# Decoder layer on eight cores: the feed-forward's output product in rounded parts, its expert sums on VectorE alone

**Profile.** How to read it: one execution, slowest core, us unless ns; L and a number is a source line. 1 busy time by engine, 2 the same in 40 slices (tenths; PEclk the granted TensorE clock), 3 DMA queues, 4 the chain that set the end, 5 groups by cost and what they waited for, 6 DMA issues and landing times. The chain is left out here.

```text
span 1027.9 us, 15783 instructions; the slowest of 8 cores (1013.7 to 1027.9 us)
## 1 busy us (share of the span) xinstructions
PE 882.3 (86%) x6220; PEld 542.1 (53%) x6220; DVE 615.0 (60%) x983; ACT 357.0 (35%) x624; POOL 368.2 (36%) x213
## 2 busy tenths in 40 slices
PE   4999997788888888989999897999827856999997
PEld 3777886555555434444444443443215644666664
DVE  6433202788888529275777676785134639987871
ACT  2232322334333202104655444555611232333331
POOL 3121112454545216403665355547624111222120
PEclk9999998799999989999999888999957987888899
DMA  8011003700100053705405106000049269999801
GB/s 209 32 62 41 21 1 75 235 3 33 33 23 23 33 143 112 195 0 147 102 2 119 27 2 134 12 12 12 11 109 339 98 226 339 346 336 349 337 1 41
DMA packets 32361, 112.41 MB, mean 109 GB/s; under 512 B 7520, under 2 KB 9952, under 8 KB 30240
## 3 DMA queue, kind: packets, MB, share of 16 engines
q1 hardware_dynamic: 32288, 111.40, 34.9%
HBM read 97.63 MB, written 13.76 MB: 108 GB/s over the span
## 5 line engine op out<-in xcount | busy, mean ns | idle before, releaser
L1072 DVE TENSOR_REDUCE c_neg_max<-c_ps_max 128x1 f32<-128x1024 f32 x128 | 150.3, 1217 | 66.4 <-PE c_ps_max L1257 65.3
L1190 ACT ACTIVATE c_pt<-c_ps_s 128x512 f32<-128x512 f32 x256 | 139.0, 595 | 115.2 <-PE c_ps_s L1233 105.1
L1012 POOL TENSOR_TENSOR c_pt_pair<-c_pt 128x2048 f32<-128x2048 f32 x32 | 146.1, 4571 | 67.8 <-ACT c_pt L1190 67.8
L1233 PE MATMUL c_ps_s<-c_qs,c_ks 100*128 100x512 f32 x256 | 97.9, 455 | 6.1 <-ACT c_pt L1190 6.1
L1257 PE MATMUL c_ps_max<-c_ks,c_qs 98*128 98x512 f32 x256 | 80.1, 436 | 19.3 <-DMA c_ks<-k_lo 11.0
L1233 PEld LDWEIGHTS c_ps_s<-c_qs,c_ks 100*128 100x128 f32 x256 | 46.0, 198 | 76.9 <-ACT c_pt L1190 52.5
L295 PE MATMUL t_bank<-t_xnt_hi,t_w_hi 128*128 128x512 f32 x192 | 77.7, 405 | 3.6 <-DVE kq L241 2.1
L295 PE MATMUL t_bank<-t_xnt_hi,t_w_lo 128*128 128x512 f32 x192 | 77.2, 402 | 0.0
L295 PE MATMUL t_bank<-t_xnt_lo,t_w_hi 128*128 128x512 f32 x192 | 77.2, 402 | 0.0
L1726 PE MATMUL f_bank<-xnt_hi,f_w_hi 128*128 128x512 f32 x128 | 62.3, 486 | 15.7 <-DVE f_w_lo L1641 15.7
L1276 PE MATMUL c_ps_ctx<-c_pt,c_vs 128*32 128x512 f32 x512 | 72.0, 636 | 0.0
(11 more groups left out here) (212 smaller groups left out, 1608.2 us busy)
## 6 DMA issues: line engine op xcount, KB each, us to landing
early<-in_tw SPq DMA_DIRECT2D x10, 3456.0 KB, 21.0
f_tw_s<-in_tw SPq DMA_DIRECT2D x6, 3456.0 KB, 22.2
t_stage<-in_wqkv SPq DMA_DIRECT2D x12, 512.0 KB, 3.3
c_ks<-k_hi SPq DMA_DIRECT2D x8, 512.0 KB, 8.6
c_qs<-q_hi SPq DMA_DIRECT2D x6, 512.0 KB, 9.9
t_xin<-in_x SPq DMA_DIRECT2D x4, 512.0 KB, 8.5
a_xs<-in_x SPq DMA_DIRECT2D x8, 256.0 KB, 2.7
a_wo_s<-in_wo SPq DMA_DIRECT2D x8, 256.0 KB, 7.2
```

The lines of the kernel that those rows point to most:

```text
L1012: pool.tensor_tensor(pt_pair[:, n % 2, :, :], pt[:, (i - 1) % 4, :, :], pt[:, i % 4, :, :], ALU.add).then_inc(pair_set, 1)
L1072: dve.tensor_reduce(neg_max[:, u:u + 1], ps_max[u % 2][:, :, :].rearrange("p t n -> p (t n)"), AX.X, ALU.max, negate=True).then_inc(c_max, 1)
L1190: act.activation(pt[:, i % 4, h, :], ps_s[h % 2][:, :], ACT.Exp, scale=SCALE).then_inc(exp_set, 1)
L1233: pe.matmul(ps_s[h % 2][:, :], ks[t % STACKS][0:ROWS, h, kb * P:(kb + 1) * P], qs[t % STACKS][0:ROWS, h, half * QH:(half + 1) * QH], start ...
```

**Starting point.**

| what | value |
|---|---|
| time, median of 3 runs | 1027.08 us (1025.82 to 1031.46) |
| span of the profiled execution, slowest core | 1027.9 us |
| spans of the eight cores | 1013.7 to 1027.9 us |
| the feed-forward stage on that core | from about 840 us to the end |
| TensorE busy, whole span | 882.3 us (86%) |
| VectorE busy, whole span | 615.0 us (60%) |
| ScalarE busy, whole span | 357.0 us (35%) |
| GpSimd busy, whole span | 368.2 us (36%) |
| TensorE, from 865.6 to 1022 us | busy throughout |
| transfers of the weights, issue to landing | 22.2 us median |

**Reference program.**

```python
def _L0_ffn_ref(hidden_states, gate_w1, gate_b1, gate_w2, gate_b2, W1, b1, W2, b2, TW1, Tb1, TW2, Tb2):
    B, S, H, F, E = (8, 1024, 512, 2048, 8)
    x = hidden_states
    h = jax.nn.relu(jnp.einsum('bsh,oh->bso', x, gate_w1) + gate_b1)
    g = jnp.einsum('bso,eo->bse', h, gate_w2) + gate_b2
    g = g.mean(axis=1)
    mW1 = W1 + jnp.einsum('be,efh->bfh', g, TW1)
    mb1 = b1 + g @ Tb1
    mW2 = W2 + jnp.einsum('be,ehf->bhf', g, TW2)
    mb2 = b2 + g @ Tb2
    u = jax.nn.gelu(jnp.einsum('bsh,bfh->bsf', x, mW1) + mb1[:, None, :])
    out = jnp.einsum('bsf,bhf->bsh', u, mW2) + mb2[:, None, :]
    return out
```

**Change tried.** The output product is computed as the hidden one is, in three matmuls of rounded parts. Its weights are rounded together with those of the hidden product (`w_hi`, `w_lo` are 768 columns wide). The activations `u` are rounded by ScalarE (`u_hi`), and GpSimd subtracts to get `u_lo`. VectorE adds all eight experts, in one chain of passes over all 768 columns; only tile 0 is cut in two pieces, the 512 columns first. ScalarE's scaling and GpSimd's additions of weights are gone. The bias sum b2 is made at the end. The ring has four buffers in place of five.

```diff
--- before.py
+++ after.py
@@ -1585,9 +1585,8 @@
     GT = 512
     GPB = S // GT
     EARLY = len(early)
-    RING = EARLY + 2
+    RING = EARLY + 1
     SPLIT = 3
-    SUMS = E - 1
     W1 = KT * P
     ex = ExitStack()
     with ex:
@@ -1597,24 +1596,25 @@
         tw_s = early + [sb(f"tw_s{r}", [P, TERMS, W]) for r in range(EARLY, RING)]
         gw2_s, gb2_s, b1_s, b2_s = gate
         hsum, hwide, g_s = sb("hsum", [P, KT]), sb("hwide", [P, KT, P]), sb("g", [P, E])
-        w_hi, w_lo = sb("w_hi", [P, SPLIT, W1], F32R), sb("w_lo", [P, SPLIT, W1], F32R)
-        w2 = sb("w2", [P, SPLIT, W - W1])
-        u = sb("u", [P, 2, S])
+        w_hi, w_lo = sb("w_hi", [P, SPLIT, W], F32R), sb("w_lo", [P, SPLIT, W], F32R)
+        u = sb("u", [P, S])
+        u_hi, u_lo = sb("u_hi", [P, 2, S], F32R), sb("u_lo", [P, 2, S], F32R)
 
         tw_in = early_in + [sem(f"tw_in{r}") for r in range(EARLY, RING)]
         g_set, g_mm = sem("g_set"), sem("g_mm")
-        b1_set, b2_set, sum1_set, sum2_set = sem("b1_set"), sem("b2_set"), sem("sum1_set"), sem("sum2_set")
+        b1_set, b2_set, sum_set = sem("b1_set"), sem("b2_set"), sem("sum_set")
         w_hi_set, w_set = sem("w_hi_set"), sem("w_set")
-        scaled_set, pair_set = sem("scaled_set"), sem("pair_set")
-        u_mm, u_set = sem("u_mm"), sem("u_set")
+        u_mm, u_set, u_hi_set, u_lo_set = sem("u_mm"), sem("u_set"), sem("u_hi_set"), sem("u_lo_set")
         o_mm, out_set = sem("o_mm"), sem("out_set")
         block = ex.enter_context(nc.Block())
+        PIECES = [(0, slice(0, W1)), (0, slice(W1, W))] + [(f, slice(0, W)) for f in range(1, FT)]
+        last_piece = lambda f: f + 1
 
         @block.sync
         def _(sp):
             for f in range(EARLY, FT):
-                wait(sp, w_set, f - RING + 1)
-                wait(sp, sum2_set, SUMS * (f - RING + 1))
+                if f >= RING:
+                    sp.wait_ge(w_set, last_piece(f - RING) + 1)
                 sp.dma_start(tw_s[f % RING][:, :, :], tw[f]).then_inc(tw_in[f % RING], 16)
             for k in range(OT):
                 for h in range(GPB):
@@ -1625,32 +1625,25 @@
 
         @block.vector
         def _(dve):
-            def summed(parts, experts, between=None):
-
-
-                for e in range(experts):
+            def summed(of, done, first, between=None):
+
+                for e in range(E):
                     if e == 2 and between is not None:
                         weights_lo(between)
-                    for of, done, first in parts:
-                        wait(dve, done, first + e)
-                        dve.scalar_tensor_tensor(out=of[:, 0, :], in0=of[:, e + 1, :], scalar=g_s[:, e:e + 1],
-                                                 in1=of[:, 0, :], op0=ALU.mult, op1=ALU.add).then_inc(done, 1)
-
-            def weights_lo(f):
-                dve.wait_ge(w_hi_set, f + 1)
-                dve.tensor_tensor(w_lo[:, f % SPLIT, :], tw_s[f % RING][:, 0, 0:W1], w_hi[:, f % SPLIT, :].bitcast(F32),
+                    wait(dve, done, first + e)
+                    dve.scalar_tensor_tensor(out=of[:, 0, :], in0=of[:, e + 1, :], scalar=g_s[:, e:e + 1],
+                                             in1=of[:, 0, :], op0=ALU.mult, op1=ALU.add).then_inc(done, 1)
+
+            def weights_lo(i):
+                f, cols = PIECES[i]
+                dve.wait_ge(w_hi_set, i + 1)
+                dve.tensor_tensor(w_lo[:, f % SPLIT, cols], tw_s[f % RING][:, 0, cols], w_hi[:, f % SPLIT, cols].bitcast(F32),
                                   ALU.subtract).then_inc(w_set, 1)
 
-            def weights(f):
+            def weights(i):
+                f, cols = PIECES[i]
                 dve.wait_ge(tw_in[f % RING], 16 * (f // RING) + 16)
-                of1, of2 = tw_s[f % RING][:, :, 0:W1], tw_s[f % RING][:, :, W1:]
-                summed(((of1, sum1_set, SUMS * f), (of2, sum2_set, SUMS * f)), E - 2, f - 1 if f > 1 else None)
-                dve.wait_ge(pair_set, f + 1)
-                dve.wait_ge(sum1_set, SUMS * f + E - 2)
-                dve.tensor_tensor(of1[:, 0, :], of1[:, 0, :], of1[:, E - 1, :], ALU.add).then_inc(sum1_set, 1)
-                dve.wait_ge(sum2_set, SUMS * f + E - 2)
-                wait(dve, o_mm, f - SPLIT + 1)
-                dve.tensor_tensor(w2[:, f % SPLIT, :], of2[:, 0, :], of2[:, E - 1, :], ALU.add).then_inc(sum2_set, 1)
+                summed(tw_s[f % RING][:, :, cols], sum_set, E * i, i - 1 if i else None)
 
 
             dve.tensor_reduce(hsum[:, :], hs[:, :, :].rearrange("p h t -> p t h"), AX.X, ALU.add).then_inc(g_set, 1)
@@ -1662,11 +1655,11 @@
             dve.tensor_tensor(g_s[:, :], bank[0][:, :E], gb2_s[:, :], ALU.add).then_inc(g_set, 1)
             dve.wait_ge(g_set, 3)
             weights(0)
-            weights_lo(0)
-            summed(((b1_s[:, :, :], b1_set, 0), (b2_s[:, :, :], b2_set, 0)), E)
-            for f in range(1, FT):
-                weights(f)
-            weights_lo(FT - 1)
+            summed(b1_s[:, :, :], b1_set, 0)
+            for i in range(1, len(PIECES)):
+                weights(i)
+            weights_lo(len(PIECES) - 1)
+            summed(b2_s[:, :, :], b2_set, 0)
             dve.wait_ge(b2_set, E)
             for k in range(OT):
                 for h in range(GPB):
@@ -1678,47 +1671,44 @@
         @block.gpsimd
         def _(pool):
             for f in range(FT):
-                pool.wait_ge(scaled_set, 2 * f + 2)
-                pool.tensor_tensor(tw_s[f % RING][:, E - 1, :], tw_s[f % RING][:, E - 1, :], tw_s[f % RING][:, E, :],
-                                   ALU.add).then_inc(pair_set, 1)
+                for h in range(GPB):
+                    n = slice(h * GT, (h + 1) * GT)
+                    pool.wait_ge(u_hi_set, GPB * f + h + 1)
+                    pool.tensor_tensor(u_lo[:, f % 2, n], u[:, n], u_hi[:, f % 2, n].bitcast(F32), ALU.subtract
+                                       ).then_inc(u_lo_set, 1)
 
         @block.scalar
         def _(act):
-            def weights_hi(f):
-                act.wait_ge(sum1_set, SUMS * (f + 1))
-                wait(act, u_mm, GPB * (f - SPLIT + 1))
-                act.activation(w_hi[:, f % SPLIT, :], tw_s[f % RING][:, 0, 0:W1], ACT.Copy).then_inc(w_hi_set, 1)
-
-            def scaled(f):
-
-                act.wait_ge(tw_in[f % RING], 16 * (f // RING) + 16)
-                for e in (E - 2, E - 1):
-                    of = tw_s[f % RING][:, e + 1, :]
-                    act.activation(of, of, ACT.Copy, scale=g_s[:, e:e + 1]).then_inc(scaled_set, 1)
+            def weights_hi(i):
+                f, cols = PIECES[i]
+                act.wait_ge(sum_set, E * (i + 1))
+                wait(act, o_mm, f - SPLIT + 1)
+                act.activation(w_hi[:, f % SPLIT, cols], tw_s[f % RING][:, 0, cols], ACT.Copy).then_inc(w_hi_set, 1)
 
             act.wait_ge(g_set, 3)
-            scaled(0)
-            scaled(1)
             weights_hi(0)
             act.wait_ge(b1_set, E)
             for f in range(FT):
+                if f == 0:
+                    weights_hi(1)
                 if f + 1 < FT:
-                    weights_hi(f + 1)
+                    weights_hi(last_piece(f + 1))
                 wait(act, o_mm, f - 1)
                 for h in range(GPB):
                     n = slice(h * GT, (h + 1) * GT)
                     act.wait_ge(u_mm, GPB * f + h + 1)
-                    act.activation(u[:, f % 2, n], bank[4 + GPB * (f % 2) + h][:, :], ACT.Gelu_apprx_tanh,
+                    wait(act, u_lo_set, GPB * (f - 1) + h + 1)
+                    act.activation(u[:, n], bank[4 + GPB * (f % 2) + h][:, :], ACT.Gelu_apprx_tanh,
                                    bias=b1_s[:, 0, f:f + 1]).then_inc(u_set, 1)
-                if f + 2 < FT:
-                    scaled(f + 2)
+                    act.wait_ge(u_set, GPB * f + h + 1)
+                    act.activation(u_hi[:, f % 2, n], u[:, n], ACT.Copy).then_inc(u_hi_set, 1)
 
         @block.tensor
         def _(pe):
             PARTS = ((0, 0), (0, 1), (1, 0))
 
             def hidden(f):
-                pe.wait_ge(w_set, f + 1)
+                pe.wait_ge(w_set, last_piece(f) + 1 if f else 1)
                 wait(pe, u_set, GPB * (f - 1))
                 for h in range(GPB):
                     for t in range(KT):
@@ -1729,12 +1719,15 @@
                     i.then_inc(u_mm, 1)
 
             def output(f):
-                pe.wait_ge(u_set, GPB * (f + 1))
-                pe.wait_ge(sum2_set, SUMS * (f + 1))
+                pe.wait_ge(u_lo_set, GPB * (f + 1))
+                pe.wait_ge(w_set, last_piece(f) + 1)
                 for k in range(OT):
                     for h in range(GPB):
-                        i = pe.matmul(bank[k * GPB + h][:, :], w2[:, f % SPLIT, k * P:(k + 1) * P],
-                                      u[:, f % 2, h * GT:(h + 1) * GT], start=f == 0, stop=f == FT - 1)
+                        for n, (wp, up) in enumerate(PARTS):
```

(4 more changed lines are left out.)

**Forecast.** TensorE was to stay the feed-forward limit, narrowly: 864.8 + 15 x 6.30 + 16 x 3.15 - 3 = 1006.7 us, plus 5.9 us of tail, gives 1012.6; predicted median 1013 us, range 1006 to 1021.

**After the run.** Run time went up by 1.4%.

The kernel got slower. In the first comparison it took 1045.6 us where the kernel before took 1029.4 (medians of six runs each); the ratio is 1.0135, with a 95% interval from 1.0073 to 1.0198. Medians of all runs include some that a lowered clock of one die disturbed; the ratios, and the clocks given for the kernel before on other chips, leave those out. On another chip, beside new runs of the kernel before, the ratio was 1.0201 (1.0149 to 1.0252).

A forecast was written before the change was run, and what follows sets the result against it.

The forecast's parts named there:

- VectorE's time for a tile: Feed-forward stage: eight passes 7.8 us, low part about 0.95, waits 0.2, so 8.9 us a tile, under TensorE's 9.45.
- this conflict: Feed-forward: VectorE beside GpSimd's subtraction needs 10.6 us a tile, ending about 1031 us; slower by over 0.5%: chance 0.03.
- a slow start beside two engines: First feed-forward tile: no slow start beside ScalarE and GpSimd any more, helping the steady stretch begin at about 864.8 us.
- A pass over 768 columns: VectorE's sums: one pass estimated at 0.97 us, replacing a pair of 512 and 256 columns at 1.10 us.
- TensorE's gain: Output product: 12 rounded matmuls take 3.15 us instead of 4.20, 1.05 us less for each of 16 tiles, 16.8 us.
- The start: Feed-forward stage: with tile 0 cut in two pieces, the steady stretch begins at about 864.8 us.
- The clock: TensorE in the feed-forward stage: granted 0.81 while weights stream in, 0.97 after; gain at the end about 3 us.
- Four buffers: Weight ring: one transfer delayed about 5 us, streaming ends near 980, weights still in time; end gain falls from 5 to 3.
- The tail: Behind the last matmul: 5.9 us, added to 1006.7 us to give 1012.6.

**Why the prediction was wrong.**

The prediction was 1013 us, a gain of 14 us; the changed kernel took 1045.6 us against 1029.4, ratio 1.0135.

**The main cause.** While GpSimd subtracts to make the low part of the activations, two of VectorE's eight passes of each tile take 1.97 and 1.94 us instead of 1.03. VectorE, now the engine that sets the pace, needs 11.18 us a tile, where TensorE before needed 10.5 (or 9.03 at the full clock). With that subtraction left out (the low part of the activations set to zero once, every matmul and pass kept), the tile took 9.24 us, the stage 175 instead of 197 us and the kernel 1018.8 us, ratio 0.9992. With GpSimd writing a constant for 3.75 us a tile in place of the subtraction, so that it reads nothing, the eight passes kept their 8.46 us and the ratio was 1.0009. With the same subtraction done by VectorE itself the tile took 10.32 us, the stage 185 us, and the ratio was 1.0102. The size fits too: the profiled run ended 33.8 us later than the 1012.6 us forecast for it, 7.2 us of that because its core came to the stage later, and 15 tiles of 11.18 - 9.45 us make 26 us.

**The step that failed** is VectorE's time for a tile: "8.9 us a tile, under TensorE's new 9.45 us. TensorE stays the limit, narrowly". The forecast gave GpSimd's subtraction no price on VectorE, and so kept TensorE as the engine that sets the pace. The price is 0.94 + 0.91 = 1.85 us a tile in the long passes, and 1.94 us by the tiles with and without it. The prediction did name this conflict as the way to a slower kernel, at 10.6 us a tile and 1.18 us a pass, but gave a slower kernel a chance of 3%. Measured were 11.18 us, and a mean pass of (1.97 + 1.94 + 6 x 1.055)/8 = 1.28 us.

**The trace of before had shown it.** The prediction put the slow first tile down as a slow start beside two engines, and counted its end as a gain. GpSimd and then VectorE, in that first tile of the kernel before:

```profile
843.63 4.24 POOL L1682 TENSOR_TENSOR early<-early 128x768 f32<-128x768 f32 x2 [29.65 <-ACT early L1697]
```

```profile
843.92 2.30 DVE L1636 SCALAR_TENSOR_TENSOR early<-early,f_g 128x512 f32<-128x512 f32 x1
...
855.46 0.74 DVE L1636 SCALAR_TENSOR_TENSOR early<-early,f_g 128x512 f32<-128x512 f32 x1
```

This pass over 512 columns took 2.30 us while GpSimd added; the one that opens the next tile, without company, took 0.74 us. ScalarE was not the cause: the four passes from 841.79 us on, beside its scaling (841.79 to 845.21 us) but nearly all ahead of GpSimd's additions, took 2.21 us, as two pairs do in the steady stretch. In the steady stretch of before the same conflict cost nothing, as VectorE had slack, 23.63 us busy of 31 between 930 and 961 us.

**A pass over 768 columns** was put at 0.97 us, with 0.2 us of waits a tile, and has a step of 1.055 us with its wait. Eight passes without company came to 9.24 - 0.87 = 8.4 us where 8.0 were reckoned; with a low part of 0.87 us in place of 0.95 the tile was 0.3 us too short. The clean tile, 9.24 us, was still under the 9.45 us of TensorE at the low clock, but above the 8.4 us (5.60 + 2.76) at the full one. Even without the conflict the margin was thin to none.

**TensorE's gain** was sized rightly. In the kernel after, 12 matmuls of the output product took 3.15 us at a granted clock of 0.81 (from 969.39 us on, in steps of 0.2625 us), where the f32 product of the kernel before took 4.20; near its end, at 1.00, they took 2.76 us, where the f32 product took 3.43 at the same clock:

```profile
1026.28 2.76 PE f_bank L1727 x12
```

But TensorE now spends what it gained waiting for VectorE.

**The start** of the steady stretch was forecast 0.8 us earlier than before. The first hidden product of tile 1 came 26.7 us after the start of the stage (873.65 - 846.97), where before it came 25.9 us after it (865.60 - 839.74). That is 1.6 us off.

**The clock.** The gain of 1.05 us a tile was reckoned at the granted clock of 0.81 that the kernel before showed on its profiled core. On the chip where the subtraction was left out, it was mostly higher. Between 898 and 980 us the kernel with VectorE's sums and the f32 output product was granted 1.00 on all eight cores, and the kernel with the subtraction on VectorE 1.00 on six of them and 0.81 on two. The kernel before was not traced there, but took 1022 us in place of 1029, with a mean granted clock over the whole kernel of 0.93 to 0.95 on its cores, where its profile had 0.91 to 0.93. At 1.00 the f32 product costs only 0.67 us more than the rounded one. That would explain why leaving the subtraction out brought the kernel level with the one before and not ahead of it; it would have been ahead where before needs 10.5 us. Both are argued from the tiles and not measured. The transfers set a bound as well: at 345 GB/s they bring a tile in 10.3 us, and one of them stood in the chain of the kernel without the subtraction.

**Four buffers** were rightly judged nearly harmless: the kernel with the sums on VectorE alone and the f32 output product had four as well and took 0.9968 of the time, with 1.0 us of VectorE's waiting put down to transfers. The delay of the streaming was larger than said: with a DMA share of 0.37 between 977.9 and 1022 us it ran, as an estimate, to about 994 us, not 980. A buffer now waits for the slower VectorE.

**The tail** was expected to stay at 5.9 us behind the last matmul, and did: from 1040.56 to 1046.4 us in the kernel after.

**What stays open.** The rounded product alone, with the helpers kept, lost 3.1 us a tile beside 5.5 us of GpSimd's reading and was the slowest kernel (ratio 1.0356). Which of its passes were held up by the subtraction and which by the addition was not separated. The kernel before was traced only for the first comparison, so its clock in the stage on the two later chips is inferred from its times and from its mean clock over the whole kernel. Four buffers were not compared with five in otherwise equal kernels. Why the granted clock differed between chips and cores is open.

**What to carry to other kernels.**

Before work is put on an engine that is idle, look for rows in which that engine and the one that sets the pace run side by side, and compare the same instruction with and without company. Work moved to GpSimd is not free for VectorE if it reads SBUF while VectorE's instructions have two inputs there: here it cost VectorE 1.9 us a tile, more than the 1.29 us of doing it itself. And when a change trades TensorE's time for VectorE's, take the sum at the full clock too: the same stage was granted 0.81 in one run and 1.00 in others.

**What the runs showed of the hardware.**

- The times fit a hold-up by whole instructions, which is inferred from them. In the changed kernel a low part begun just ahead of GpSimd's first subtraction (906.16 and 906.19 us) took 0.87 us, as everywhere else in the chain; then passes and subtractions seem to have taken turns, a subtraction of 1.29 us alone lasting about 1.97 and a pass of 1.03 lasting 1.94 to 1.97. In the first tile of the kernel before, a pass of 512 columns lost 1.6 us (2.30 instead of 0.74) beside a long addition. The Trainium skill, page "SBUF — State Buffer", section "Who interferes with whom", calls the shared pair of ports an exclusive lock and says: "Issue order, not op shape, decides who blocks." The low part, begun first and not held up, agrees with that.
- A GpSimd write of a constant over 128x2048 took 1.81 us, and VectorE's passes over 768 columns beside it stayed at 1.03 us.
- The granted clock of this stage with all eight cores at work was 0.81 on the profiled core for the kernel before (0.81 to 0.87 over the cores between 930 and 961 us), and 1.00 in another run for the kernel with VectorE's sums and the f32 output product. TensorE was busy for all of that time on the profiled core in both (31.00 of 31 us).
- The clock can differ between cores of one die in one execution: in the kernel with the subtraction on VectorE, cores 2 and 3 were granted 0.81 and cores 0 and 1 1.00 between 898 and 980 us. Their stage took 186.9 and 186.1 us against 185.0 and 184.6.
- Once VectorE needed only 9.2 us a tile, the transfers came into the chain: in the run without the subtraction one transfer of 25.8 us stands in it from 953.91 us on. The transfers ran at 345 GB/s, which is 10.3 us for each tile's 3456 KB.
